# Second elimination chain: row from the unscaled pivot row and a signed root, roots taken four at a time

## Chip, cores and metric

One Trainium2 chip, 8 cores on two dies (cores 0 to 3 and 4 to 7). All cores run the same program, each on 256 of the 2 x 1024 tokens. The metric is the device time in microseconds of the slowest core.

## The reference

Only what matters here is shown. The first layer rotates `x` in the column space of `P`, by a 64x64 rotation; the second is a modulated transformer block.

```python
U, _ = jnp.linalg.qr(P)                  # P: 288 x 64
R = expm(skew(silu(cond) @ W.T + b))     # one 64 x 64 rotation per batch entry
z = jnp.einsum('btn,nd->btd', x, U)
x = x + jnp.einsum('btd,nd->btn', jnp.einsum('btd,bde->bte', z, R) - z, U)
...                                      # adaLN attention and MLP of width 1152
```

The kernel never forms the QR. It factors the 64x64 matrix `Z = P^T P` by elimination (the first chain), and eliminates a second matrix `M`, the top 64 rows of `P` plus or minus the triangular factor of `Z` (the second chain). The sign of each pivot of `M` picks plus or minus. Both chains give `W_sb`, out of which the rotation of all tokens is made.

## The kernel before

**Stages.** Until about 134 us the two chains run on VectorE, with all the work that needs no chain beside them: loads, the modulation vector, the matrix exponential, splits of fp32 weights into two fp16 parts on ScalarE, and products of the weights with `x` on TensorE. After the chains come the rotation, q, k and v, 32 slots of attention (L1428, L1013, L1442), the projection and the MLP.

**The chains in time.** 64 pivots are done in 8 blocks of 8 (`BLK`). A block takes 11 slots (`CYCLE`): 8 slots for its pivots and 3 for the trip to the next block. The second chain runs the same pattern `M_LAG` = 4 slots later. A pivot of the first chain is: reciprocal of the pivot (`z_pivot`, L1625), outer product (`z_product`, L1634), subtraction (`z_subtract`, L1644). A pivot of the second is: three instructions for the row `w_rows` (L1654, L1661, L1667), reciprocal (L1673), product (L1681), subtraction in the next slot (L1697). ScalarE gives it the square root of the reciprocal pivot (`root`, L715) and the pivot row of the first chain scaled by it (`r_row`, L722), one of each in every slot.

**The trips.** At the end of block b of the first chain TensorE turns its columns (L1079 and L1081, which needs `z_scaled`), VectorE copies them (`keep_z_rows`, L1708), TensorE updates `Z` (L1086, L1087), VectorE spreads the next block over a mask (L1597), TensorE broadcasts it (`rep_z`, L1066), and VectorE loads it (L1610). ScalarE copies two more columns (`own_z`, L701) and the second chain has the same trip: `w_rows` of its last pivot, L1092, L1094 (needs `m_scaled`, L1714), L1718, L1098, L1099, L1597, `rep_m` (L1070), L1620, with `own_m` on ScalarE (L709, L710).

**Order.** Each engine runs an order that is written out by hand; a wait holds all that stands behind it. TensorE's order for a block is: `beside_elimination(b)`, `update_z(b)`, `rep_z(b+1)`, `update_m(b)`, `rep_m(b+1)`. Between them stand fixed numbers of useful passes (`gap`, table `GAPS`) and of dummy matmuls of 128x128 (`keep_clock`, L1298, table `CHAIN_IDLE`), which keep its clock up. `rep_m(b+1)` so stands ahead of all that TensorE does beside block b+1, and ahead of `update_z(b+1)`. ScalarE's side work hangs on slots too: `own_z(4)`, a part of `scale_w1` and then `keep_z0(0)` follow each other, and TensorE waits for `keep_z0(0)` in `coordinates(1)` (L1132), ahead of `update_m(3)`. GpSimd turns the roots into `W_plus` once a block (`inverse_rows`, L544 and on).

Of the kernel before, what the change touches and what calls it, by code (L numbers as in the profile page):

```python
# [91 lines left out]
def build(nc, x_own, x_t, cond_t, P, P_t, W_fold, b_fold, w_mod, b_mod_cols, b_mod, w_qkv, b_qkv, g_q, g_k,  # L92
          w_proj, b_proj, w1, b1_cols, w2, b2, out):
    with ExitStack() as ctx:
# [174 lines left out]
        z_root, z_prod_ok, z_sub_ok, r_row_ok, z_scaled_ok = sem("z_root"), sem("z_prod_ok"), sem("z_sub_ok"), sem("r_row_ok"), sem("z_scaled_ok")  # L269
# [1 line left out]
        m_repped, m_loaded, m_rest_ok, sign_ok, m_row_ok = sem("m_repped"), sem("m_loaded"), sem("m_rest_ok"), sem("sign_ok"), sem("m_row_ok")
# [418 lines left out]
        def _(act):  # L690
# [25 lines left out]

            def r_row(s):

                b, k = divmod(s, BLK)
                act.wait_ge(z_root, s + 1)  # L720
                act.wait_ge(z_own, b + 1)
                act.activation(r_rows[:, b % 2, k, k:BLK + 1], z_blk[:, b % Z_SLOTS, k, k:BLK + 1], ACT.Copy,  # L722
                               scale=inv_root[:, s:s + 1]).then_inc(r_row_ok, 1)
# [869 lines left out]
        def _(dve):  # L1593
# [53 lines left out]
            def m_positive(s):  # L1647

                k = s % BLK
                wait_column(dve, m_loaded, m_sub_ok, s)  # L1650
                if k == 0:
                    dve.wait_ge(m_own, s // BLK + 1)
                row = m_blk[:, k, k:BLK + 1]
                dve.scalar_tensor_tensor(out=m_pos[:, k:BLK + 1], in0=m_blk[:, k, k:k + 1].broadcast_to([D, BLK + 1 - k]), scalar=0.0, in1=row,  # L1654
                                         op0=ALU.is_ge, op1=ALU.mult)

            def m_remainder(s):

                b, k = divmod(s, BLK)
                dve.wait_ge(r_row_ok, s + 1)  # L1660
                dve.tensor_tensor(m_rest[:, k:BLK + 1], r_rows[:, b % 2, k, k:BLK + 1], m_blk[:, k, k:BLK + 1], ALU.subtract).then_inc(m_rest_ok, 1)  # L1661

            def m_row(s):

                k = s % BLK
                dve.wait_ge(m_rest_ok, s + 1)
                dve.scalar_tensor_tensor(out=w_rows[:, k, k:BLK + 1], in0=m_pos[:, k:BLK + 1], scalar=2.0, in1=m_rest[:, k:BLK + 1],  # L1667
                                         op0=ALU.mult, op1=ALU.add).then_inc(m_row_ok, 1)
# [505 lines left out]
```

## Time and profile before

| | us |
|---|---|
| median of 3 runs (lowest to highest) | 236.46 (234.92 to 237.31) |
| the profiled execution | 236.36 |
| its span, slowest core (core 4) | 234.5 |
| spans of the 8 cores | 229.8 to 234.5 |
| mean granted TensorE clock of the cores | 0.78 to 0.838 of full |

The profiled execution is 1.9 us longer than the span of its slowest core, and 0.1 us below the median. Times in the rows are from the start of the span of core 4. Engines are PE (TensorE matmul), PEld (its weight loads), DVE (VectorE), ACT (ScalarE), POOL (GpSimd). A row of the order in time gives start, length, engine, line, instruction, output and inputs with shapes, the count, and in brackets the idle time ahead of it with what ended it.

### The profile page before, as it was taken

To read this page: it belongs to the slowest core of one execution; us is meant where nothing else is said; L and a number is where in the kernel's file an instruction comes from. 1 tells how busy PE (TensorE), PEld (TensorE's weight loads), DVE (VectorE), ACT (ScalarE), POOL (GpSimd) and SP (SyncE) were. 2 spreads that over 40 slices of the span, in tenths; PEclk is the share of its full clock that TensorE was granted. 3 is DMA by queue.
4 is the path that set the end of the run, shared out by engine and by line. 5 is a ranking of instruction groups with operands and counts; after the bars stand their busy time and mean duration, and the time that the engine had idled before them with its cause. 6 is when DMAs were issued, how large, how long until landed. Compare 5 with 4: busy or idle time off the path is not lost.

```text
span 234.5 us, 4831 instructions; the slowest of 8 cores (229.8 to 234.5 us)
## 1 busy us (share of the span) xinstructions
PE 202.5 (86%) x1521; PEld 127.9 (55%) x1521; DVE 154.4 (66%) x799; ACT 131.3 (56%) x364; POOL 68.6 (29%) x159
## 2 busy tenths in 40 slices
PE   1909999999984998899999997979989996796894
PEld 1805869766561553456666554645334331785783
DVE  0793695569897757568778639799887512278662
ACT  2731573399999539834445325683768887013420
POOL 2770065000079704130101103234444661014000
PEclk9985555899997555555555598599999999589999
DMA  1999999989397789730002000000000000000001
GB/s 23 188 243 312 207 231 263 193 67 260 79 268 56 27 62 115 85 39 4 1 0 19 3 0 0 1 0 3 3 0 4 0 6 4 6 0 0 3 0 52
DMA packets 9125, 16.57 MB, mean 71 GB/s; under 512 B 2110, under 2 KB 6887, under 8 KB 8808
## 3 DMA queue, kind: packets, MB, share of 16 engines
q1 hardware_dynamic: 7592, 13.48, 28.2%
q0 software_dynamic: 1504, 2.73, 9.8%
q8 instruction: 14, 0.23, 0.4%
q14 instruction: 15, 0.12, 0.2%
HBM read 12.43 MB, written 0.29 MB: 54 GB/s over the span
## 4 chain that ended last, share of the span: by engine, by line
PE 54%; ACT 16%; DVE 11%; issue 9%; DMA 6%; SPq 1%; POOL 1%; POOLq 0%; ACTq 0%; DVEq 0%
PE ps L1208 9%; PE ps L1298 7%; DMA a_mod<-in_w_mod 6%; PE ps L1442 4%; PE ps L1588 3%; PE ps L1109 3%; PE ps L1580 3%; PE ps L1428 2%; PE ps L1267 2%; ACT a_prob L1013 2%; DVE a L1864 2%; PE ps L1211 2%; PE ps L1542 2%; PE ps L1261 2%; PE ps L1368 1%
## 5 line engine op out<-in xcount | busy, mean ns | idle before, releaser
L1298 PE MATMUL ps<-ident 128*128 128x128 f32 x230 | 41.2, 336 | 0.0
L1298 PEld LDWEIGHTS ps<-ident 128*128 128x128 f32 x230 | 35.9, 239 | 4.8 <-issue 4.1
L1013 ACT ACTIVATE a_prob<-ps 128x1024 f32<-128x1024 f32 x32 | 31.4, 1027 | 10.2 <-PE ps L1428 10.2
L1208 PE MATMUL ps<-a_wh,a_x 128*128 128x288 f16 x72 | 24.4, 409 | 0.0
L1442 PE MATMUL ps<-a_prob,a_x 128*32 128x256 f32 x256 | 20.2, 391 | 1.0 <-POOL a_x L649 0.8
L726 ACT ACTIVATE a<-ps 128x288 f32<-128x288 f32 (+7 forms) x28 | 10.4, 387 | 14.2 <-PE ps L1551 7.9
L722 ACT ACTIVATE r_rows<-z_blk,inv_root 64x9 f32<-64x9 f32 (+3 forms) x64 | 18.3, 287 | 0.0
L715 ACT ACTIVATE inv_root<-z_rcp 64x1 f32<-64x1 f32 x64 | 12.5, 195 | 10.1 <-DVE z_rcp L1625 9.7
L1644 DVE SCALAR_TENSOR_TENSOR z_blk<-z_prod,z_rcp,z_blk 64x63 f32<-64x63 f32 (+6 forms) x56 | 14.8, 265 | 0.9
L1208 PE MATMUL ps<-a_wh,a_prob 128*128 128x288 f16 x36 | 14.8, 410 | 0.0
L1428 PE MATMUL ps<-a_mod 64*128 64x256 f16 x128 | 13.7, 273 | 0.8 <-DVE a_mod L1936 0.6
L1697 DVE SCALAR_TENSOR_TENSOR m_blk<-m_prod,m_rcp,m_blk 64x64 f32<-64x64 f32 (+6 forms) x56 | 13.9, 248 | 0.4
L1654 DVE SCALAR_TENSOR_TENSOR m_pos<-m_blk 64x9 f32<-64x9 f32 (+7 forms) x63 | 10.1, 161 | 4.1 <-ACT m_blk L710 3.0
L1667 DVE SCALAR_TENSOR_TENSOR w_rows<-m_pos,m_rest 64x9 f32<-64x9 f32 (+7 forms) x63 | 10.8, 172 | 2.2
L1634 DVE TENSOR_TENSOR z_prod<-z_blk 64x63 f32<-64x63 f32 (+6 forms) x56 | 10.9, 194 | 1.9 <-ACT z_blk L701 1.9
L1708 DVE COPY z_rows<-ps 8x192 f32<-8x192 f32 x7 | 2.4, 344 | 14.1 <-PE ps L1081 14.1
L1208 PEld LDWEIGHTS ps<-a_wh,a_x 128*128 128x128 f16 x72 | 8.4, 124 | 5.2 <-issue 1.2
L1109 PE MATMUL ps<-a_mod,silu 96*32 96x288 f32 x36 | 6.2, 687 | 5.4 <-DMA a_mod<-in_w_mod 5.4
L1625 DVE RECIPROCAL z_rcp<-z_blk 64x1 f32<-64x1 f32 x64 | 9.7, 152 | 1.1
L1681 DVE TENSOR_TENSOR m_prod<-m_blk,w_rows 64x64 f32<-64x64 f32 (+6 forms) x56 | 10.4, 186 | 0.0
L1673 DVE RECIPROCAL m_rcp<-w_rows 64x1 f32<-64x1 f32 x63 | 9.6, 152 | 1.1
L544 POOL TENSOR_TENSOR inv_sq<-inv_root 64x8 f32<-64x8 f32 x8 | 3.1, 387 | 24.0 <-ACT inv_root L715 23.9
(331 smaller groups left out, 476.9 us busy)
## 6 DMA issues: line engine op xcount, KB each, us to landing
a_prob<-in_W_fold SPq DMA_DIRECT2D x1, 2304.0 KB, 26.8
a_mod<-in_w_mod SPq DMA_DIRECT2D x1, 1944.0 KB, 13.2
a_prob<-in_w SPq DMA_DIRECT2D x1, 1296.0 KB, 6.5
a_x<-in_x_own SPq DMA_DIRECT2D x1, 1152.0 KB, 31.9
a_mod<-in_w SPq DMA_DIRECT2D x1, 1152.0 KB, 14.3
a_x<-in_x_t SPq DMA_DIRECT2D x1, 1024.0 KB, 15.2
a_w<-in_w_qkv SPq DMA_DIRECT2D x1, 864.0 KB
a_w<-a_prob POOLq DMA_DIRECT2D x3, 216.0 KB, 6.1
```

The costliest lines, as they stand in the source:

```text
L715: act.activation(inv_root[:, s:s + 1], z_rcp[:, s:s + 1], ACT.Sqrt).then_inc(z_root, 1)
L722: act.activation(r_rows[:, b % 2, k, k:BLK + 1], z_blk[:, b % Z_SLOTS, k, k:BLK + 1], ACT.Copy, scale=inv_root[:, s:s + 1]).then_inc(r_row ...
L1013: act.activation(prob[:, n % SLOTS, :], ps[:, slot:slot + 2, :].rearrange("p a q -> p (a q)"), ACT.Exp, scale=HD ** -0.5).then_inc(exp_don ...
L1109: mm = pe.matmul(ps[32 * g:32 * g + 32, bank, 0:H], silu[:, k, :], w_mod_sb[:, k, H * blk:H * blk + H], start=(k == 0), stop=(k == NC - 1) ...
L1208: pe.matmul(to, xs[:, c, tokens], w[:, c, cols], start=(pas == 0), stop=False)
L1298: pe.matmul(ps[:, bank, 0:P128], ident[:, :], ident[:, :], start=True, stop=True)
L1428: mm = pe.matmul(ps[:, 2 * (n % 2) + e, OWN * h:OWN * h + OWN], k_op[rows, 2 * u + h, tile(t)], q_op[rows, 2 * u + h, :], start=True, stop ...
L1442: mm = pe.matmul(ps[32 * h:32 * h + 32, 4 + u // 2, OWN * (u % 2):OWN * (u % 2) + OWN], v_op[:, t, HG * u + h, :], prob[:, n % SLOTS, at:a ...
L1634: dve.tensor_tensor(z_prod[:, 0:n, 0:n + 2], blk[:, k + 1:BLK, k:k + 1].broadcast_to([D, n, n + 2]), blk[:, k:k + 1, k + 1:BLK + 2].broadc ...
L1644: dve.scalar_tensor_tensor(out=rest, in0=z_prod[:, 0:n, 0:n + 2], scalar=z_rcp[:, s:s + 1], in1=rest, op0=ALU.mult, op1=ALU.subtract, reve ...
L1667: dve.scalar_tensor_tensor(out=w_rows[:, k, k:BLK + 1], in0=m_pos[:, k:BLK + 1], scalar=2.0, in1=m_rest[:, k:BLK + 1], op0=ALU.mult, op1=A ...
L1697: dve.scalar_tensor_tensor(out=rest, in0=m_prod[:, 0:n, 0:n], scalar=m_rcp[:, s:s + 1], in1=rest, op0=ALU.mult, op1=ALU.subtract, reverse1 ...
```

## The change

The second chain's row is scaled by the root of the pivot instead of the first chain's row being scaled by its inverse; this leaves all quotients of the second chain as they are. ScalarE takes the roots of the pivots themselves, four in one instruction (`half_roots`, in the slots of pivots 3 and 7), and the inverse roots of a block in one (`inverse_roots`). VectorE joins the sign of the second chain's pivot with the root by bit operations (`m_sign`), and one instruction makes the row (`m_row`). `M_LAG` goes from 4 to 5, and VectorE's order within a slot is new: `z_product` for the next pivot stands last, `keep_z_rows` and the loads stand ahead of `m_reciprocal` and `m_product`. The tables of gaps and dummies stay.

```diff
-M_LAG = 4
+M_LAG = 5
+HALF = BLK // 2
+SIGN_BIT = -(1 << 31)
...
-                pool.wait_ge(z_root, BLK * b + BLK)
+                pool.wait_ge(z_root, b + 1)
...
-            def root(s):
...
-            def r_row(s):
...
+            def half_roots(b, half):
+
+                cols = slice(HALF * half, HALF * half + HALF)
+                act.wait_ge(z_rcp_ok, BLK * b + HALF * half + HALF)
+                act.wait_ge(z_sub_ok, subs(BLK * b + HALF * half + HALF - 2))
+                wait(act, q_ok, BLK * (b - 1))
+                act.activation(roots[:, b % 2, cols], diagonal_of(b)[:, cols], ACT.Sqrt).then_inc(roots_ok, 1)
+
+            def inverse_roots(b):
+                cols = slice(BLK * b, BLK * b + BLK)
+                act.wait_ge(z_rcp_ok, BLK * b + BLK)
+                act.activation(inv_root[:, cols], z_rcp[:, cols], ACT.Sqrt).then_inc(z_root, 1)
...
-                if z_step_of(slot) is not None:
-                    root(z_step_of(slot))
-                if slot > 0 and z_step_of(slot - 1) is not None:
-                    r_row(z_step_of(slot - 1))
+                if k in (HALF - 1, BLK - 1) and b < BLOCKS:
+                    half_roots(b, k // HALF)
+                if k == BLK and b < BLOCKS:
+                    inverse_roots(b)
...
-            def m_positive(s):
...
-            def m_remainder(s):
...
+            def m_sign(s):
+
+                b, k = divmod(s, BLK)
                 wait_column(dve, m_loaded, m_sub_ok, s)
+                dve.wait_ge(roots_ok, 2 * b + k // HALF + 1)
+                dve.tensor_scalar(q_signed[:, k:k + 1].bitcast(I32), m_blk[:, k, k:k + 1].bitcast(I32), SIGN_BIT, roots[:, b % 2, k:k + 1].bitcast(I32),
+                                  ALU.bitwise_and, ALU.bitwise_or).then_inc(q_ok, 1)
+
+            def m_row(s):
...
+                dve.wait_ge(q_ok, s + 1)
+                dve.scalar_tensor_tensor(out=w_rows[:, k, k:BLK + 1], in0=m_blk[:, k, k:BLK + 1], scalar=q_signed[:, k:k + 1],
+                                         in1=z_blk[:, b % Z_SLOTS, k, k:BLK + 1], op0=ALU.mult, op1=ALU.add).then_inc(m_row_ok, 1)
...
             z_pivot(0)
+            z_product(0)
             for slot in range(CHAIN_SLOTS):
...
                 if before is not None and before < D - 1:
                     m_subtract(before)
                 if zs is not None:
-                    z_product(zs)
-                if go:
-                    m_positive(ms)
-                    m_remainder(ms)
-                    m_row(ms)
-                if zs is not None:
                     z_subtract(zs)
                 if go:
-                    m_reciprocal(ms)
-                    m_product(ms)
+                    m_sign(ms)
+                    m_row(ms)
                 if z_trip == 0:
                     keep_z_rows(b)
...
                 if z_step_of(slot + 1) is not None:
                     z_pivot(z_step_of(slot + 1))
+                if go:
+                    m_reciprocal(ms)
+                    m_product(ms)
+                if z_step_of(slot + 1) is not None:
+                    z_product(z_step_of(slot + 1))
                 if m_trip == 0:
                     keep_m_rows(bm)
```

## Rows read from the trace of the kernel before

**Rows 1.** Page: busy time of the engines; granted TensorE clock, 40 slices of 5.9 us.

```profile
PE 202.5 (86%) x1521; PEld 127.9 (55%) x1521; DVE 154.4 (66%) x799; ACT 131.3 (56%) x364; POOL 68.6 (29%) x159
...
PEclk9985555899997555555555598599999999589999
```

**Rows 2.** Order in time, TensorE, blocks 6 and 7: the last broadcast, the chains' end.

```profile
124.51 0.47 PE L1070 MATMUL ps<-m_mask,ones 64*64 64x64 f32 x2
...
133.53 0.47 PE L1348 MATMUL ps<-ident,W_sb 64*64 64x64 f32 x2
```

**Rows 3.** Order in time, TensorE: where it waited in blocks 2 to 5.

```profile
56.97 0.30 PE L1086 MATMUL ps<-z_rows 8*64 8x40 f32 x2 [0.59 <-DVE z_rows L1708]
...
68.58 0.30 PE L1086 MATMUL ps<-z_rows 8*64 8x32 f32 x2 [0.91 <-DVE z_rows L1708]
...
73.98 0.60 PE L1132 MATMUL ps<-a_x,p_h 128*64 128x512 f16 x1 [3.31 <-ACT z0T L726]
...
92.06 0.38 PE L1092 MATMUL ps<-ident,w_rows 64*8 64x64 f32 x2 [0.78 <-DVE w_rows L1667]
...
99.13 0.69 PE L1263 MATMUL ps<-ident,scaled_i 64*64 64x128 f32 x2 [0.67 <-ACT a_expm L726]
```

**Rows 4.** Order in time, VectorE: one slot of both chains in block 2.

```profile
52.37 0.28 DVE L1697 SCALAR_TENSOR_TENSOR m_blk<-m_prod,m_rcp,m_blk 64x64 f32<-64x64 f32 x1
...
52.68 0.16 DVE L1654 SCALAR_TENSOR_TENSOR m_pos<-m_blk 64x8 f32<-64x8 f32 x1
...
52.95 0.16 DVE L1667 SCALAR_TENSOR_TENSOR w_rows<-m_pos,m_rest 64x8 f32<-64x8 f32 x1
53.04 0.21 DVE L1644 SCALAR_TENSOR_TENSOR z_blk<-z_prod,z_rcp,z_blk 64x8 f32<-64x8 f32 x1
...
53.25 0.18 DVE L1681 TENSOR_TENSOR m_prod<-m_blk,w_rows 64x49 f32<-64x49 f32 x1
...
53.47 0.27 DVE L1697 SCALAR_TENSOR_TENSOR m_blk<-m_prod,m_rcp,m_blk 64x49 f32<-64x49 f32 x1
```

**Rows 5.** Order in time, VectorE: trip from block 5 to 6.

```profile
104.27 0.35 DVE L1708 COPY z_rows<-ps 8x192 f32<-8x192 f32 x1 [1.46 <-PE ps L1081]
...
107.23 0.15 DVE L1667 SCALAR_TENSOR_TENSOR w_rows<-m_pos,m_rest 64x2 f32<-64x2 f32 x1
...
107.72 0.16 DVE L1714 TENSOR_TENSOR m_scaled<-m_blk,m_rcp 64x8 f32<-64x8 f32 x1
```

**Rows 6.** Order in time, TensorE: the turns of that trip; the next block's.

```profile
107.97 0.38 PE L1092 MATMUL ps<-ident,w_rows 64*8 64x64 f32 x2
108.16 0.41 PE L1094 MATMUL ps<-neg_eye,m_scaled 64*8 64x64 f32 x2
...
122.28 0.38 PE L1092 MATMUL ps<-ident,w_rows 64*8 64x64 f32 x2
```

**Rows 7.** Order in time, VectorE: a reduction of `w_sum`; a slow subtraction in block 4.

```profile
27.99 0.73 DVE L1730 TENSOR_REDUCE w_sum<-a_w 128x32 f32<-128x576 f32 x1
...
74.14 1.34 DVE L1644 SCALAR_TENSOR_TENSOR z_blk<-z_prod,z_rcp,z_blk 64x48 f32<-64x48 f32 x1
```

**Rows 8.** Page: ScalarE's instructions for the second chain.

```profile
L722 ACT ACTIVATE r_rows<-z_blk,inv_root 64x9 f32<-64x9 f32 (+3 forms) x64 | 18.3, 287 | 0.0
L715 ACT ACTIVATE inv_root<-z_rcp 64x1 f32<-64x1 f32 x64 | 12.5, 195 | 10.1 <-DVE z_rcp L1625 9.7
```

**Rows 9.** Order in time, ScalarE: the first and last of the stretch without idle time.

```profile
45.04 0.19 ACT L701 ACTIVATE z_blk<-ps 64x16 f32<-64x16 f32 x1 [6.28 <-DVE z_mask L1597]
...
72.04 0.18 ACT L701 ACTIVATE z_blk<-ps 64x16 f32<-64x16 f32 x1
72.11 1.15 ACT L726 ACTIVATE a_mod<-a_mod 96x1152 f32<-96x1152 f32 x1
```

**Rows 10.** Order in time, TensorE: eight dummy matmuls at half and at full clock.

```profile
30.55 2.07 PE L1298 MATMUL ps<-ident 128*128 128x128 f32 x8
...
50.30 1.16 PE L1298 MATMUL ps<-ident 128*128 128x128 f32 x8
```

More of the change, by code:

```diff
@@ L239, in build @@
         z_blk = sb("z_blk", [D, Z_SLOTS, BLK, BLK + 2])
-        r_rows = sb("r_rows", [D, 2, BLK, BLK + 1])
+        roots, q_signed = sb("roots", [D, 2, BLK]), sb("q_signed", [D, BLK])
         m_blk = sb("m_blk", [D, BLK + 1, BLK + 1])
@@ L243, in build @@
         inv_root, inv_sq = sb("inv_root", [D, D]), sb("inv_sq", [D, 2, BLK])
-        w_rows, m_pos, m_rest = sb("w_rows", [D, BLK, BLK + 1]), sb("m_pos", [D, BLK + 1]), sb("m_rest", [D, BLK + 1])
+        w_rows = sb("w_rows", [D, BLK, BLK + 1])
         z_prod, m_prod = sb("z_prod", [D, 7, 9]), sb("m_prod", [D, 8, 8])
@@ L268, in build @@
         z_own, z_masked, z_repped, z_loaded, z_rcp_ok = sem("z_own"), sem("z_masked"), sem("z_repped"), sem("z_loaded"), sem("z_rcp_ok")
[L269 removed]
+        z_root, z_prod_ok, z_sub_ok, roots_ok, z_scaled_ok = sem("z_root"), sem("z_prod_ok"), sem("z_sub_ok"), sem("roots_ok"), sem("z_scaled_ok")
         z_turned, z_rows_ok, z_updated, m_own, m_masked = sem("z_turned"), sem("z_rows_ok"), sem("z_updated"), sem("m_own"), sem("m_masked")
[L271 removed]
+        m_repped, m_loaded, q_ok, sign_ok, m_row_ok = sem("m_repped"), sem("m_loaded"), sem("q_ok"), sem("sign_ok"), sem("m_row_ok")
         m_rcp_ok, m_prod_ok, m_sub_ok, m_scaled_ok, m_turned = sem("m_rcp_ok"), sem("m_prod_ok"), sem("m_sub_ok"), sem("m_scaled_ok"), sem("m_turned")
@@ L710, in own_m, with diagonal_of @@
                 act.activation(m_blk[:, 0:BLK, BLK], N[:, cols], ACT.Copy).then_inc(m_own, 1)
-            def root(s):
-                act.wait_ge(z_rcp_ok, s + 1)
-                act.activation(inv_root[:, s:s + 1], z_rcp[:, s:s + 1], ACT.Sqrt).then_inc(z_root, 1)
-            def r_row(s):
[L719 to L723, printed above, removed]
+            def diagonal_of(b):
+                return z_blk[:, b % Z_SLOTS, :, :].rearrange("p a j -> p (a j)")[:, 0:BLK * (BLK + 2):BLK + 3]
+            def half_roots(b, half):
[8 more added lines that the diff above has]
+                act.activation(inv_root[:, cols], z_rcp[:, cols], ACT.Sqrt).then_inc(z_root, 1)
             def copy(to, src, signal, scale=1.0):
@@ L1645, in z_subtract @@
                                          op0=ALU.mult, op1=ALU.subtract, reverse1=True).then_inc(z_sub_ok, 1)
-            def m_positive(s):
-                k = s % BLK
+            def m_sign(s):
+                b, k = divmod(s, BLK)
                 wait_column(dve, m_loaded, m_sub_ok, s)
-                if k == 0:
[L1652 to L1655, printed above, removed]
-            def m_remainder(s):
[L1659 to L1668, printed above, removed]
+                dve.wait_ge(roots_ok, 2 * b + k // HALF + 1)
+                dve.tensor_scalar(q_signed[:, k:k + 1].bitcast(I32), m_blk[:, k, k:k + 1].bitcast(I32), SIGN_BIT, roots[:, b % 2, k:k + 1].bitcast(I32),
+                                  ALU.bitwise_and, ALU.bitwise_or).then_inc(q_ok, 1)
+            def m_row(s):
+                b, k = divmod(s, BLK)
+                if k == 0:
+                    dve.wait_ge(m_own, b + 1)
+                dve.wait_ge(q_ok, s + 1)
+                dve.scalar_tensor_tensor(out=w_rows[:, k, k:BLK + 1], in0=m_blk[:, k, k:BLK + 1], scalar=q_signed[:, k:k + 1],
+                                         in1=z_blk[:, b % Z_SLOTS, k, k:BLK + 1], op0=ALU.mult, op1=ALU.add).then_inc(m_row_ok, 1)
             def m_reciprocal(s):
```

## The prediction

> **What bounds the kernel now.** I read the page's busy times and clock first [rows 1]: TensorE is busy 86% of the span, the other engines 29% to 66%, and the granted clock is at half, the 1.2 GHz level, through slices 13 to 22, some 76 to 134 us. Then the order in time of TensorE to the end of the chains: the last broadcast is at 124.51 and `W_sb` is turned at 133.53 [rows 2]. What follows is the same chain of work whatever came before, 101.0 us of span. So the change is worth what it does to 133.53, and the question is who sets that.
>
> TensorE's own waits answer it [rows 3]. In blocks 2 to 7 I find only these of over half a microsecond: 0.59 and 0.91 for `z_rows`, 3.31 for ScalarE's copy `z0T`, 0.78 for `w_rows`, 0.67 for ScalarE in the exponential. Everywhere else TensorE goes from instruction to instruction, through useful passes and dummies whose number is fixed, and VectorE is the one that waits (1.46 us for the turned columns in the trip to block 6 [rows 5]). So from `rep_m(b)` to `update_z(b)` TensorE sets the pace, and between `update_z(b)` and `rep_m(b+1)` the two engines are nearly even: the last row of the second chain starts at 107.23 and TensorE takes it at 107.97 [rows 5, 6]. A shorter VectorE slot gains nothing there; a later `rep_m` costs in full.
>
> **VectorE's step.** The change removes three instructions of a pivot and adds two. Two prices of order come from one slot [rows 4]. An instruction that needs nothing of the one ahead starts about 0.07 us before that one ends (0.16 long, next start 0.09 later). One that needs its result starts 0.04 after its end (0.18 long, next start 0.22 later). The old slot is 53.47 - 52.37 = 1.10 us. The new row starts with a chain: subtract, sign, row, reciprocal, each needing the one before. `m_row` has a column as its scalar, as L1644 has: 0.21 long at 64x8, where L1667 with a constant is 0.16. `m_sign` also reads a column and is not in the trace: between 0.15 and 0.21, I take 0.20, since the column decides. Start to start: subtract to sign 0.33 (behind `z_subtract`), sign to row 0.24, row to reciprocal 0.25, to product 0.08, to the next subtract 0.23: 1.13 us. At the low price of both it is 1.03. So a slot is -0.07 to +0.03 us, and I count 0 for it.
>
> The page "VectorE: DVE Perf Modes" of the Trainium skill, section "Rules for kernel authors", says of chained operations to minimise their count and not their semaphores. By it a slot with eight instructions for nine would come to 1.10 x 8/9 = 0.98 us, an estimate by that page. The rows above speak against it here, as a neighbour that depends costs 0.11 us more than one that doesn't. Even 0.98 would not change the sum, since TensorE sets the pace.
>
> **The trip, one slot later.** With a lag of 5, four second-chain steps instead of three stand between `z_rows` and the last row. Old, that stretch is 107.23 - 104.27 = 2.96 us. New, I walk it with the prices above; the mask and the load still wait for TensorE for part of it: 4.4 us (4.2 at the low price). The row starts at 104.27 + 4.4 = 108.7, so L1092 at 108.9 instead of 107.97. `m_scaled` follows the row by 0.45 (old 107.72 - 107.23 = 0.49), ends at 109.3, and L1094 moves from 108.16 to 109.3: 1.15 us; 0.9 at the low price. Behind it `m_rows`, the update, the mask and `rep_m` are bound by TensorE and move with it. I take 1.1 for each trip to blocks 5, 6 and 7. Trip to block 1: the turned row now comes behind one reduction of 0.73 us [rows 7] that stood behind it before, so 1.1 plus part of that: 1.4. Trip to block 2, at full clock: 1.0.
>
> **Where VectorE was late.** TensorE waited 0.59 and 0.91 for `z_rows` in blocks 2 and 3 [rows 3]; now it arrives later itself and these waits go: -0.5 and -0.8. In trip 2 to 3 nothing was spare: +1.3.
>
> **ScalarE.** It has no idle time from 45.04 to past 73 us [rows 9], and L722 and L715 take 18.3 + 12.5 us of busy time [rows 8]; overlap taken off, a pair is about 0.28 us of it, so some 4.6 us go in this stretch for 0.7 us of new roots. Then `own_z(4)` no longer starts late. But it waits for the mask, and behind it stand the 1.15 us copy [rows 9] and `z0T`. `z_rows` was copied 0.4 before 68.58 [rows 3], at 68.2; with it at 68.2 + 2.4 = 70.6 the mask comes at 71.7, `own_z` at 71.9, `z0T` at 73.0, TensorE resumes at 73.7 instead of 73.98. The row needed next comes at 70.6 + 4.4 = 75.0 and L1092 at 75.3, as before. VectorE has slow instructions there, one of 1.34 us for about 0.26 [rows 7]; they were hidden and now may fall on the path: 0 to 2 us, I take 0.2. So the delay of 2.4 us at `z_rows(3)` is down to 0.3 at `rep_m(4)`.
>
> **Later blocks.** In the trip to block 5 the wait for `own_z` stays, since the splits of `w2` ahead of it stay: +1.1 with the lag. TensorE's 0.67 us wait for the exponential [rows 3] loses 0.5, as ScalarE's queue there is shorter. Then +1.1 and +1.1. In the last block TensorE takes 9.0 us from `rep_m(7)` [rows 2] and VectorE's eight slots, at about 1.0 each, 8.0: nothing back.
>
> **Sum**, as delay of the end of the chains: `rep_m(1)` 1.4, `rep_m(2)` 2.4, `z_rows(2)` 1.9, `rep_m(3)` 3.2, `z_rows(3)` 2.4, `rep_m(4)` 0.3, `rep_m(5)` 1.4, exponential -0.5, `rep_m(6)` 2.0, `rep_m(7)` 3.1, end 3.1 us. Against the profiled execution of 236.36 (0.1 below the median): 239.5 us, 1.3% slower. The other additions are hidden: GpSimd gets its inverse roots up to two slots later, and `W_plus` of a block is needed only three blocks on or at the end, five slots after the last root; if that cover went it would cost its five small operations once.
>
> **Rivals.**
> *Clock stays up (faster).* Place: TensorE at 70.7 to 74. The clock fell right after the 3.31 us without work [rows 1, 3]. If that gap shrinks to about 1 us and the clock holds at its 2.4 GHz level, blocks 4 to 6 are bound by VectorE. At full clock a block takes 68.58 - 56.97 = 11.6 us [rows 3], at half clock 122.28 - 107.97 = 14.3 [rows 6]; 2.7 a block, some 7 us over the four from 74 to 134 with the exponential's own chain against it: 239.5 - 7 = 232.5. It decides from about 3 us regained, that is, if the clock outlives block 4. Against it: these blocks have no dummies, VectorE and ScalarE leave TensorE waiting at full clock, and the new waits for the later row stand there too. The page "TensorE: Matmul & The Clock Gate" of the Trainium skill, section "The HAM clock gate", says that activity releases the throttle and idleness brings it back; by it closing the gap is a gain of this size. The trace agrees that the fall follows idleness, but the long half-clock stretch without idle time shows that being busy in these rows does not raise it. Chance 0.20.
> *Cheap trips.* The low prices hold and the slow VectorE instructions stay hidden: 0.3 less in each of seven trips, 237.3. Chance 0.16.
> *Clock falls earlier (slower still).* The new waits of 0.7 to 1 us in blocks 1 to 3 drop the clock there. Eight dummies take 2.07 us at half and 1.16 at full clock [rows 10], so a stretch of 5 us grows by up to 4; with the clock back in between about 2.5: 242. Chance 0.16.
> *The change doesn't act.* The bit operation could be turned into something longer, or ScalarE's work stay the critical one: near 236.4. Chance 0.03.
> The forecast: 0.45, itself 238 to 241.
>
> **Numbers.** 1%, or 2.4 us, is about what a measurement of this kernel can tell from no change. Faster by that: 0.20 of the clock rival and a little of the rest, 0.21. Within: cheap trips, no effect, and the lower end of the forecast, 0.27. Slower: 0.52. The range 233.8 to 242.2 cuts off part of either clock rival.
>
> **What would show it.** In the trace after: L1708 to the last L1092 of a trip grows from 3.7 to about 4.6 us at half clock, and TensorE gets waits for `w_rows` in nearly every trip; VectorE's full slot stays within 0.1 us of 1.10 with eight instructions; `m_sign` is 0.15 to 0.21 us; the gap before the second half of `coordinates` shrinks from 3.3 to about 1 us; the granted clock falls near 74 us all the same. If the clock is up at 90 us, or if L1092 finds its row ready in most trips, the forecast is wrong.

## The result and the profile after

The changed kernel takes 241.69 us (median of 4 runs, 240.77 to 242.62) against 236.36 us (4 runs, 234.92 to 237.31) for the kernel before: ratio 1.0238, 95% interval 1.0184 to 1.0292. It is slower by 5.3 us, where 3.1 were forecast. Some executions of any kernel here are some per cent longer, at a lower granted clock on one die; the ratios leave these out, while the medians count every run. The profiled execution took 242.45 us; its slowest core is core 6 with a span of 240.7.

The page of the kernel after (busy times, granted clock in slices of 6.0 us, then its groups of instructions: busy us and mean ns of one, idle time ahead of them and what ended most of it):

```profile
PE 200.3 (83%) x1521; PEld 124.6 (52%) x1521; DVE 151.8 (63%) x736; ACT 116.3 (48%) x260; POOL 68.4 (28%) x159
...
PEclk9965569979795555555555699769999999889999
...
L1666 DVE SCALAR_TENSOR_TENSOR w_rows<-m_blk,q_signed,z_blk 64x9 f32<-64x9 f32 (+7 forms) x63 | 15.0, 238 | 7.5 <-ACT m_blk L712 4.8
...
L1657 DVE TENSOR_SCALAR q_signed<-m_blk,roots 64x1 int32<-64x1 int32 x63 | 12.7, 202 | 1.3
...
L1097 PE MATMUL ps<-ident,w_rows 64*8 64x64 f32 x14 | 2.5, 272 | 9.9 <-DVE w_rows L1666 9.9
```

Against [rows 1], ScalarE has 15 us less work and VectorE 2.6 less, and the time is longer all the same. The clock is at half in slices 12 to 21 (the first is slice 0), some 72 to 132 us; before it was some 76 to 134. New is the last row: TensorE now waits 9.9 us in all for `w_rows`, in each of seven trips. A new name stands in the first group: `w_rows` waited 4.8 us for ScalarE's `m_blk`.

VectorE's slot in block 2 on the same core 6, in order of time (start, length); it answers to [rows 4]:

```profile
49.89 0.28 DVE L1696 SCALAR_TENSOR_TENSOR m_blk<-m_prod,m_rcp,m_blk 64x64 f32<-64x64 f32 x1
...
50.22 0.20 DVE L1657 TENSOR_SCALAR q_signed<-m_blk,roots 64x1 int32<-64x1 int32 x1
50.46 0.22 DVE L1666 SCALAR_TENSOR_TENSOR w_rows<-m_blk,q_signed,z_blk 64x8 f32<-64x8 f32 x1
...
51.01 0.26 DVE L1696 SCALAR_TENSOR_TENSOR m_blk<-m_prod,m_rcp,m_blk 64x49 f32<-64x49 f32 x1
```

From subtraction to subtraction it is 1.12 us, with eight instructions for nine; the old slot was 1.10. Sign to row, where the second needs the first, is 0.24 from start to start. The Trainium skill's page "VectorE: DVE Perf Modes", section "Rules for kernel authors", advises to minimise the number of chained operations and not the semaphores between them; at these sizes the trace does not agree, as an instruction less bought nothing (1.12 us for 1.10).

The trip from block 5 to 6 on core 4, the core that was shown of before: VectorE first, then TensorE [rows 5, 6].

```profile
105.54 0.34 DVE L1707 COPY z_rows<-ps 8x192 f32<-8x192 f32 x1 [3.07 <-PE ps L1086]
...
109.97 0.21 DVE L1666 SCALAR_TENSOR_TENSOR w_rows<-m_blk,q_signed,z_blk 64x2 f32<-64x2 f32 x1
...
110.40 0.16 DVE L1713 TENSOR_TENSOR m_scaled<-m_blk,m_rcp 64x8 f32<-64x8 f32 x1
```

```profile
110.23 0.38 PE L1097 MATMUL ps<-ident,w_rows 64*8 64x64 f32 x2 [0.92 <-DVE w_rows L1666]
110.62 0.38 PE L1099 MATMUL ps<-neg_eye,m_scaled 64*8 64x64 f32 x2
...
112.64 0.47 PE L1075 MATMUL ps<-m_mask,ones 64*64 64x64 f32 x2
...
125.68 0.38 PE L1097 MATMUL ps<-ident,w_rows 64*8 64x64 f32 x2 [0.93 <-DVE w_rows L1666]
```

From `z_rows` to the last row it is now 4.43 us (2.96 before), and from `z_rows` to L1097 4.69 us (3.70). At L1097 VectorE is the one that comes last: TensorE waited 0.92 us for it, and before not at all.

Because each core has its own waits for loads, I read the chains on all eight cores. Each block is cut in two at TensorE: the **trip** T, from the turn of the first chain's rows to the next `rep_m`, and the **stay** S, from there to the next turn. T34 is the trip from block 3 to block 4, S4 the stay in block 4. Means over the eight cores of the profiled execution, in us, worked out from the starts of these matmuls in the order in time; the last column is when `W_sb` is turned. The rows under the first two are the experiments of the next section.

```
                 T01  S1   T12  S2   T23  S3   T34  S4   T45  S5   T56  S6   T67  S7   end
before            9.4  9.6  8.0  5.7  6.7  5.5 12.4  8.3  8.4  8.3  6.8  7.4  6.7  8.7 132.1
after            11.0  8.9  8.4  5.8  7.2  5.9 12.3  8.3  9.7  6.9  7.8  7.4  7.9  9.0 136.5
before_lag5      10.8 10.1  8.0  5.5  7.0  6.4 12.0  8.4  9.4  7.3  7.6  7.4  7.4  8.6 135.7
before_lag5_own  10.7  9.9  8.0  5.5  6.9  5.5 11.5  8.3  9.4  7.2  7.6  7.5  7.5  8.7 134.2
own_early        11.1  9.4  8.4  5.7  7.1  5.5 11.4  8.3  9.7  7.0  7.9  7.5  7.9  9.0 135.7
lag4              9.8  9.5  7.3  5.5  6.6  5.6 16.3  8.3  8.6  7.0  6.7  7.5  6.6  9.0 134.1
lag4_pairs        9.7  9.8  7.5  5.5  6.0  5.0 15.7  8.3  8.6  6.9  6.8  7.4  6.7  9.1 132.7
after_late       11.0  9.9  8.3  5.7  7.5  5.8  9.3  9.6  9.7  6.9  7.9  7.4  7.9  9.1 135.4
before_lag3       9.2  8.8  9.8  6.5  5.6  5.9 12.7  8.7  7.3  9.3  6.3  8.1  6.8  8.7 133.4
lag4_late         9.4  8.7  8.5  5.8  6.0  5.0 10.2 12.3  8.6  7.0  6.8  7.5  6.8  9.0 131.2
before_w          9.5  9.1  7.4  5.5  7.1  6.2 14.2  8.3  8.4  8.3  6.8  7.4  6.7  8.5 133.3
before_late_w     9.2  8.6  9.3  6.0  6.6  5.7 10.6  9.8  8.4  8.3  6.7  7.4  6.7  8.6 132.2
lag4_late_w       9.4  9.0  8.0  5.6  6.0  5.0 12.4  9.2  8.6  7.0  6.8  7.5  6.8  9.1 130.1
lag4_after_z0     9.3  8.4  8.8  5.9  6.0  5.0  8.2  8.7  8.6  9.0  6.9  7.5  6.8  8.9 128.0
```

T45 to T67 differ little from core to core. S1 and T12 do: where TensorE's clock or a load is late, S1 is 12.7 or T12 12 to 13 us on single cores, and a difference of 1 us in their means says nothing. T12 is one: it is 7.1 to 7.5 us on seven cores of before and 13.3 on the eighth, and 8.3 to 8.5 on all eight of after, so it grew by about 1.2 though the mean shows 0.4. After the chains every core of before needs 99.5 to 101.0 us, every core of after 99.5 to 100.1. So the whole loss is in the chains: 4.4 us in the mean of the cores. The slowest core adds to it: core 6 of after ends its chains 7.1 us later than the latest of before (140.7 against 133.6).

### The profile page after: what moved, and what is told of

Its sections match the earlier page's. It is cut to its first block, busy times and chain, and to the rows that moved or that the text cites. A ratio compares the mean times of both kernels' runs of the same rounds, so it can differ in the third digit from the quotient of the medians.

```text
span 240.7 us, 4679 instructions; the slowest of 8 cores (234.2 to 240.7 us)
## 1 busy us (share of the span) xinstructions
PE 200.3 (83%) x1521; PEld 124.6 (52%) x1521; DVE 151.8 (63%) x736; ACT 116.3 (48%) x260; POOL 68.4 (28%) x159
## 4 chain that ended last, share of the span: by engine, by line
PE 39%; SPq 23%; DVE 21%; issue 6%; ACT 5%; DMA 4%; POOL 1%; POOLq 0%; ACTq 0%; DVEq 0%
SPq L390 8%; PE ps L1213 7%; SPq L376 5%; PE ps L1447 4%; DMA a_mod<-in_w 4%; PE ps L1593 3%; PE ps L1585 3%; DVE w_rows L1666 2%; PE ps L1190 2%; PE ps L1433 2%; SPq L395 2%; PE ps L1421 2%; SPq L401 2%; ACT a_prob L1018 2%; SPq L374 2%
## 5 line engine op out<-in xcount | busy, mean ns | idle before, releaser
L1303 PE MATMUL ps<-ident 128*128 128x128 f32 x230 | 40.2, 330 | 0.0
L1303 PEld LDWEIGHTS ps<-ident 128*128 128x128 f32 x230 | 34.7, 231 | 5.0 <-issue 4.3
L1213 PE MATMUL ps<-a_wh,a_x 128*128 128x288 f16 x72 | 23.4, 394 | 0.0
L1666 DVE SCALAR_TENSOR_TENSOR w_rows<-m_blk,q_signed,z_blk 64x9 f32<-64x9 f32 (+7 forms) x63 | 15.0, 238 | 7.5 <-ACT m_blk L712 4.8
L1649 DVE SCALAR_TENSOR_TENSOR z_blk<-z_prod,z_rcp,z_blk 64x63 f32<-64x63 f32 (+6 forms) x56 | 14.2, 254 | 0.2
L1213 PE MATMUL ps<-a_wh,a_prob 128*128 128x288 f16 x36 | 14.1, 393 | 0.0
L1657 DVE TENSOR_SCALAR q_signed<-m_blk,roots 64x1 int32<-64x1 int32 x63 | 12.7, 202 | 1.3
L731 ACT ACTIVATE a_expm<-ps 64x128 f32<-64x128 f32 (+1 forms) x14 | 3.7, 263 | 14.9 <-PE ps L1272 13.9
L1097 PE MATMUL ps<-ident,w_rows 64*8 64x64 f32 x14 | 2.5, 272 | 9.9 <-DVE w_rows L1666 9.9
L1114 PE MATMUL ps<-a_mod,silu 96*32 96x288 f32 x36 | 4.9, 602 | 5.6 <-DMA a_mod<-in_w_mod 5.6
L1447 PEld LDWEIGHTS ps<-a_prob,a_x 128*32 128x32 f32 x256 | 5.1, 108 | 8.1 <-issue 4.4
## 6 DMA issues: line engine op xcount, KB each, us to landing
a_x<-in_x_t SPq DMA_DIRECT2D x1, 1024.0 KB, 15.3
```

The source lines that it names most:

```text
L731: act.activation(to, src, ACT.Copy, scale=scale).then_inc(signal, 1)
L1213: pe.matmul(to, xs[:, c, tokens], w[:, c, cols], start=(pas == 0), stop=False)
L1303: pe.matmul(ps[:, bank, 0:P128], ident[:, :], ident[:, :], start=True, stop=True)
L1447: mm = pe.matmul(ps[32 * h:32 * h + 32, 4 + u // 2, OWN * (u % 2):OWN * (u % 2) + OWN], v_op[:, t, HG * u + h, :], prob[:, n % SLOTS, at:a ...
L1649: dve.scalar_tensor_tensor(out=rest, in0=z_prod[:, 0:n, 0:n + 2], scalar=z_rcp[:, s:s + 1], in1=rest, op0=ALU.mult, op1=ALU.subtract, reve ...
L1657: dve.tensor_scalar(q_signed[:, k:k + 1].bitcast(I32), m_blk[:, k, k:k + 1].bitcast(I32), SIGN_BIT, roots[:, b % 2, k:k + 1].bitcast(I32), ...
```

## The experiments

Each kernel ran beside runs of the kernel before on the same chip, whose median was between 235.45 and 236.26 us. The time of a kernel is that of its slowest core, and it turned out to depend on one late core in eight; so beside each time stands its **median core**, the median span over all cores of all its runs. That is 231.9 to 232.3 for the kernel before beside all of these, and 236.7 for the changed kernel.

### Which part costs: the lag, or the new row

**before_lag5** is the kernel before with a lag of five.

```
-M_LAG = 4
+M_LAG = 5
```

> The kernel before with M_LAG = 5 and nothing else. Theory A: the trip is later in all seven blocks and own_m stands behind the w1 copies, with no relief for ScalarE: 241 to 245. Rival B (the step): no change, 236.4 within 0.7. Rival C: 238 to 242 by a lower clock only, without waits for w_rows.

Measured: 240.77 us, ratio 1.0233 (1.0175 to 1.0290), median core 235.8. That is all but 0.05% of the changed kernel's ratio, without the new row, the new roots or the new order. Every trip whose length is steady is longer: T01 by 1.4 us, T45 by 1.0, T56 by 0.8, T67 by 0.7. Theory A had 241 to 245, and the time is just under that; the waits for `w_rows` that it named are there in six or seven trips of every core, and rival C's number, 238 to 242, was to come without them. To each of the last three trips the new row adds another 0.2 to 0.5. At the end of the chains the lag alone costs 3.6 of the 4.4 us. The 0.8 left is less than S1 differs by (10.1 and 8.9), so what the row costs is known from these trips only.

**lag4** is the changed kernel with the lag put back.

```
-M_LAG = 5
+M_LAG = 4
```

> The changed kernel with M_LAG back at 4; own_m then stands ahead of the side work of slot 3 again. Theory A (the later trip of the second chain, plus own_m(3) behind ScalarE's w1 copies, make the loss): both go and ScalarE's relief stays, 232.5 to 236 us, at or below the kernel before; TensorE's waits for w_rows fall from 9.5 to under 3 us. Rival B (VectorE's new step is dearer by its chain of dependent instructions): nearly all of the loss stays, 239 to 242. Rival C (TensorE's clock): 238 to 242 with the clock as low as in the changed kernel.

Measured: 238.75 us, ratio 1.0091 (1.0030 to 1.0152), median core 233.4: between the numbers of A and B. It is in the range of rival C, the clock; but the mean granted clock over the cores of the profiled executions is 0.81 for before and after alike, and what is long here is a wait. The trips are back (T45 8.6, T56 6.7, T67 6.6), but T34 is 16.3. On core 2, ScalarE and VectorE in order of time:

```profile
58.58 0.20 ACT L723 ACTIVATE roots<-z_blk 64x4 f32<-64x4 f32 x1
...
67.99 1.16 ACT L875 ACTIVATE w_h<-a_mod 128x1152 f16<-128x1152 f32 x1 [9.21 <-DMA a_mod<-in_w]
71.36 1.15 ACT L875 ACTIVATE w_h<-a_mod 128x1152 f16<-128x1152 f32 x1
74.72 0.19 ACT L723 ACTIVATE roots<-z_blk 64x4 f32<-64x4 f32 x1
```

Between the two sets of roots of block 3 ScalarE waits 9.2 us for the load of the first MLP weight and then scales it, and VectorE stands at `m_sign`. On core 1, where the load was earlier, VectorE lost 5.25 us:

```profile
66.90 0.20 DVE L1657 TENSOR_SCALAR q_signed<-m_blk,roots 64x1 int32<-64x1 int32 x1 [5.25 <-ACT roots L723]
```

So the lag of five had a use for roots taken behind this load: it gives the second four another slot. It pays for that in every trip.

### Where the early trips lost more than forecast

**own_early** and **before_lag5_own** keep `own_m` in slot 3 at a lag of five, in the changed kernel and in the one before. The condition `k == M_LAG - 1` had moved it to slot 4, behind the scalings of slot 33.

```
-                if k == M_LAG - 1 and 0 < b < BLOCKS:
+                if k == M_LAG - 2 and 0 < b < BLOCKS:
                     own_m(b)
```

> The changed kernel with own_m(b) one slot earlier in ScalarE's order, ahead of the side work of slot 3 (the w1 copies and their wait for the load), lag 5 kept. Theory A: VectorE's wait for m_blk in block 3 (2.6 to 4.8 us) falls under 0.5 us and 1.5 to 3.5 us of the time go, 238 to 240; the waits for w_rows stay at 8 to 10 us. Rivals B and C: within 0.7 us of 241.7.

> The kernel before with M_LAG = 5 and own_m(b) kept in slot 3, ahead of the side work. Theory A: 1 to 3 us below before_lag5, 240 to 243, so the lag by itself costs 4 to 6 us. Rival B: 236.4 within 0.7.

Why it matters shows on ScalarE of the changed kernel, core 6, and behind it on VectorE:

```profile
61.21 0.21 ACT L723 ACTIVATE roots<-z_blk 64x4 f32<-64x4 f32 x1 [0.43 <-DVE z_rcp L1630]
65.87 1.16 ACT L875 ACTIVATE w_h<-a_mod 128x1152 f16<-128x1152 f32 x1 [4.46 <-DMA a_mod<-in_w]
66.94 1.15 ACT L731 ACTIVATE w_l<-a_mod 128x1152 f16<-128x1152 f32 x1
68.00 0.15 ACT L711 ACTIVATE m_blk<-ps 64x8 f32<-64x8 f32 x1
68.05 0.16 ACT L712 ACTIVATE m_blk<-ps 64x8 f32<-64x8 f32 x1
```

```profile
68.25 0.22 DVE L1666 SCALAR_TENSOR_TENSOR w_rows<-m_blk,q_signed,z_blk 64x9 f32<-64x9 f32 x1 [4.81 <-ACT m_blk L712]
```

ScalarE reached the scalings early, waited 4.46 us for the load, and two copies of 0.15 us stood behind. The other cores wait 1.1 to 3.3 us for `m_blk` there. In before_lag5, core 4 shows the same in the old code:

```profile
66.92 0.16 DVE L1654 SCALAR_TENSOR_TENSOR m_pos<-m_blk 64x9 f32<-64x9 f32 x1 [6.92 <-ACT m_blk L710]
```

Measured: own_early 241.26 us, ratio 1.0237 (1.0187 to 1.0287), median core 236.4, where 238 to 240 was expected. The wait for `m_blk` is gone and T34 fell from 12.3 to 11.4, but on six cores `m_sign` now waits 0.5 to 3.2 us for the second four roots, and 0.8 us of chain did not show in the time. before_lag5_own: 238.43 us, ratio 1.0115 (1.0049 to 1.0181), median core 233.8. That is below the 240 to 243 expected, though the step from before_lag5, 2.3 us in time and 2.0 in median core, is inside the expected 1 to 3. By the median core, half of the lag's loss in the old code is this place (2.0 of 3.9 us); by the end of the chains it is 1.5 of 3.6. In the new code the roots take it over.

**after_late** and **lag4_late** move the scalings of the two weights behind these roots, at a lag of five and of four (`M_LAG = 4` for the second).

```
-WEIGHT_SLOTS = (33, 34, 35, 36, 37, 39, 41, 48, 49, 52)
+WEIGHT_SLOTS = (37, 38, 39, 41, 42, 43, 44, 48, 49, 52)
```

> The changed kernel as it is, five slots behind, with the same scalings moved to the same later side slots: the copies of M and N for block 3 (own_m(3), in slot 4 of the block) are then no longer behind them. Theory A (about 1 to 2 us of the loss is the wait of m_row for m_blk behind the scalings and the load; the rest is the trip that comes a slot later): the 1.1 to 4.8 us wait of w_rows for m_blk is gone, the stretch from z rows to rep_m(4) falls from 12.3 to about 11 us, and the time is 238 to 240 us. Rival B (the lag costs everything and the wait for m_blk is cover for the same trip): that stretch stays within 0.5 us of 12.3 and the time within 1 us of the changed kernel's.

Measured: 242.50 us, ratio 1.0271 (1.0173 to 1.0368), median core 236.1; the time that was expected, 238 to 240, is missed. T34 fell by 3.0 us, more than expected, S4 grew by 1.3, and the chains end 1.1 us earlier. The rest of the way is longer by about as much (two of the eight cores need 105 us after the chains; below). With five slots the steady trips stay as long as they were: T01 11.0, T45 9.7, T56 and T67 7.9.

> The changed kernel with the second chain four slots behind again, and the seven scalings of the first MLP weight and the four of the projection weight moved on ScalarE from side slots 33 to 37, 39 and 41 to side slots 37, 38, 39, 41, 42, 43 and 44, so that block 3's second four roots stand ahead of them. Theory A (with a lag of four, what costs is only that these four roots stand behind the scalings and their wait for the weight's load): the stretch from the turn of block 3's z rows to rep_m(4) falls from 16.3 us (mean of the cores at lag four) to 10 to 11.5 us, VectorE's wait for roots in m_sign is gone, and the time is 232 to 235.5 us, below the kernel before. Rival B (other work pays: the copy of z0T, the exponential's rounds and the projection are pushed later by the later scalings): that stretch falls, but later stretches grow, and the time is 236.5 us or more.

Measured: 236.46 us, ratio 1.0014 (0.9972 to 1.0057), median core 231.4; no gain in time, where A had 232 to 235.5. T34 came down from 16.3 to 10.2, as theory A has it, and S4 went up from 8.3 to 12.3, as the rival has it, though not for the work it named. The waits of TensorE on core 1 (us in total, times, longest):

```profile
PE ps L1190 <- DMA a_wh<-a_w: 5.0, 1, 5.0
...
PE ps L1137 <- ACT z0T L731: 4.6, 1, 4.6
```

The second is the gap of 3.31 in [rows 3] that I had followed. The first stands in neither the kernel before nor the changed one: TensorE now comes to `basis_weights(0)` ahead of the DMAs that complete its weight.

**lag4_pairs** takes the roots two at a time, in slots 1, 3, 5 and 7, at a lag of four; the count that `m_sign` waits for follows.

```
-HALF = BLK // 2
+HALF = 2
-                if k in (HALF - 1, BLK - 1) and b < BLOCKS:
+                if k < BLK and k % HALF == HALF - 1 and b < BLOCKS:
-                dve.wait_ge(roots_ok, 2 * b + k // HALF + 1)
+                dve.wait_ge(roots_ok, BLK // HALF * b + k // HALF + 1)
```

> The changed kernel with a lag of four slots and the roots taken two at a time (in slots 1, 3, 5 and 7 of each block) instead of four at a time, the scalings where they were. Theory A (it is the tie of four roots to slot 7, behind four slots of scalings, that makes block 3 slow at lag four): the first pair that the second half of the block needs is ready two slots earlier, the stretch from z rows of block 3 to rep_m(4) falls from 16.3 to 12 to 13.5 us, and the time is 235 to 237 us. Rival B (ScalarE's wait for the weight's load, in slot 33, holds every root after it alike, so pairs gain nothing): the stretch stays above 15 us, and the time at 238 to 240 us.

Measured: 240.71 us (237.01 in the profiled execution), ratio 1.0241 (1.0189 to 1.0292), median core 233.2. T34 fell only from 16.3 to 15.7: the rival's side. On core 0 the pairs of slots 5 and 7 start at 65.49 and 68.94, behind the weight scalings that begin at 62.11, since the load's wait stands in slot 33, ahead of both. It was the place in the queue, not the number of roots in one instruction.

### Is less lag better still?

> The kernel before with the second chain three slots behind the first instead of four; nothing else is changed. Theory A (every slot of lag is worth one slot of VectorE in each trip in which TensorE waits for w_rows last, by the same mechanism as the loss at five): each of the trips 1 to 2, 4 to 5, 5 to 6 and 6 to 7 gets 0.5 to 1.2 us shorter or, where z_rows or the replication of the first chain ends the wait instead, stays; the time is 231 to 235 us. Rival B (four slots was where the other chain's trip takes over as the one that ends last; the lag costs only above it): every trip stays within 0.3 us and the time is 235.5 to 237.5 us. Rival C (the scaled row of ScalarE is not ready one slot earlier: m_rest waits for r_rows in many slots): above 238 us.

The edit is `M_LAG = 3` in the kernel before. Measured: 242.95 us in the median of four runs, but these are 237.67, which is the profiled one, and 241.46 to 245.41 with granted clocks down to 0.73 on single cores; so there is no ratio (median core 234.4), and how much slower it is stays open. That it is not in A's 231 to 235 is clear. T45 fell by 1.1, to 7.3, as theory A has it. It was given back at once in block 5, where TensorE now stood for the exponential (core 0):

```profile
98.79 0.69 PE L1263 MATMUL ps<-ident,scaled_i 64*64 64x128 f32 x2 [2.15 <-ACT a_expm L726]
...
113.25 0.68 PE L1261 MATMUL ps<-a_expm,scaled_i 64*64 64x128 f32 x2 [0.72 <-ACT a_expm L726]
```

S5 is 9.3 for 8.3 and S6 8.1 for 7.4. The first of these waits is 2.1 to 2.2 us on all eight cores, for at most 1.0 before. So in blocks 5 and 6, with three slots the exponential ends last, and with five, by the waits for `w_rows`, the second chain's row does. Rival C's waits for `r_rows` are small: the kernel before has those in block 3 too, and new is one of 0.7 us near 98 us on all eight cores.

### What the new row is worth when its surroundings fit

**lag4_late_w** adds one move to lag4_late; **before_w** makes this move alone in the kernel before, and **before_late_w** both moves there.

```
             inverse_rows(1)
 
+            low_w()
             pool.wait_ge(fold_loaded, 16)
...
-            low_w()
             inverse_rows(2)
```

> The changed kernel with a lag of four slots and the later scalings (lag4_late), and one more move: GpSimd issues the two accumulating DMAs that complete the half-precision input weight (a_wh) before it waits for the folded angles, not after; the weight's halves are there at about 47 us, the DMAs were issued at 65 us and landed at about 82 us, where TensorE stood 5 us for them. Theory A (in lag4_late the gain of the shorter trips only ended in this wait, and the late roots of block 4 with it): TensorE's wait at basis_weights(0) is gone, the stretch from rep_m(4) to the turn of block 4's z rows falls from 12.3 us (mean of the cores) to 8.5 to 9.5, the mean span of the cores falls from 231.6 to 228 to 230 us, and the time is 231.5 to 234 us. Rival B (the DMA engines are busy to 0.93 to 1.0 between 54 and 74 us whatever is issued first: what a_wh gains, the first MLP weight and the gates lose, and the waits only change their name): mean span within 0.7 us of 231.6, time 235 to 237 us.

> The kernel before with only GpSimd's two accumulating DMAs moved ahead of its wait for the folded angles: a control for lag4_late_w. Theory A (in the kernel before nothing waits for a_wh for long, since block 3's trip ends late anyway): the time is within 1 us of 235.7 us. Rival B (the earlier DMAs delay the first MLP weight, whose landing ScalarE waits for in slot 33): slower by 1 us or more.

> The kernel before with both moves of the surroundings, the later scalings on ScalarE and the earlier DMAs on GpSimd: against lag4_late_w only the second chain's row and the roots differ, at the same lag of four. Theory A (the new row with its roots is no faster than the old one once both lags are four: 8 VectorE instructions for 9, but two dependent ones in a row, and 0.2 us more in each trip): its time is within 1 us of lag4_late_w's. Rival B (ScalarE, relieved of 63 scaled rows and 48 single roots, carries the gain): it is slower than lag4_late_w by 1.5 us or more, as the scalings of the old rows queue behind the weight's scalings.

Measured: lag4_late_w 238.92 us, ratio 1.0061 (1.0006 to 1.0117), but median core 231.3; before_w 237.61 us, ratio 1.0075 (1.0050 to 1.0101), median core 233.6; before_late_w 236.03 us, ratio 0.9979 (0.9942 to 1.0017), median core 231.8. In lag4_late_w the wait for `a_wh` is gone and S4 is 9.2, as theory A has it; T34 rose from 10.2 to 12.4, as the rival has it. On core 6, TensorE:

```profile
72.85 0.60 PE L1137 MATMUL ps<-a_x,p_h 128*64 128x512 f16 x1 [7.89 <-ACT z0T L731]
```

The earlier DMAs delay the first MLP weight, and `z0T` stands behind its scalings. In before_w the same delay shows alone: ScalarE waits 2.0 to 6.1 us for this load on all eight cores (three of before didn't wait), T34 is 14.2 for 12.4, and the median core is 1.3 us longer. And before_late_w against lag4_late_w compares old and new row in the same surroundings. It was expected within 1 us in time and missed: it is 2.9 us faster, as its slowest core is, in the profiled execution, one whose clock stayed low (last section). By the median core it is 0.5 us behind, and its chains end 2.1 us later. So while that load is in the way, the new row and roots save about 2 us of chain on average and nothing in the time.

**lag4_after_z0** takes the load's wait out of the way of `z0T`.

```
-WEIGHT_SLOTS = (37, 38, 39, 41, 42, 43, 44, 48, 49, 52)
+WEIGHT_SLOTS = (40, 41, 42, 43, 44, 45, 49, 48, 51, 52)
```

> As lag4_late_w (the changed kernel, lag four, GpSimd's DMAs for a_wh early), but with all six scalings of the first MLP weight in side slots 40 to 45, behind the copy of z0T in slot 40, and those of the projection weight in 49 and of the second MLP weight in 48, 51 and 52. Theory A (what was left in lag4_late_w on the path of the chains is ScalarE's wait for the weight's load ahead of the copy of z0T, 2.8 to 7.9 us of TensorE): the stretch from the turn of block 3's z rows to rep_m(4) falls from 12.4 us (mean of the cores) to 8.5 to 9.5, the chains end at 126 to 128.5 us instead of 130.1, and the median core of all runs comes to 228 to 230 us. The time of the slowest core is another matter: if the clock of some core stays at its lower level for 20 us after the chains, as in cores 0 and 6 of lag4_late_w (4 to 5 us each), the time is 234 to 237 us; if not, 230.5 to 233. Rival B (the load's wait only moves on to block 4, where the roots of slot 43 and the exponential stand behind it): the stretches from rep_m(4) to rep_m(5) grow by what T34 loses, the chains end within 1 us of 130.1, and the median core stays at 231 us.

Measured: 234.96 us (13 runs) against 236.26 (17 runs), ratio 0.9915 (0.9866 to 0.9965), median core 227.4 for 232.1. It is 0.9% faster in time than the kernel before, a small difference whose interval leaves out 1, and 4.7 us in the median core; so it beats the changed kernel too. The chains end at 128.0, in the middle core at 126.9. TensorE on core 2:

```profile
67.58 0.28 PE L1097 MATMUL ps<-ident,w_rows 64*8 64x64 f32 x2 [0.70 <-DVE w_rows L1666]
...
85.31 0.38 PE L1097 MATMUL ps<-ident,w_rows 64*8 64x64 f32 x2 [1.06 <-DVE w_rows L1666]
92.93 0.69 PE L1268 MATMUL ps<-ident,scaled_i 64*64 64x128 f32 x2 [1.95 <-ACT a_expm L731]
```

No wait of over 0.6 us for `z0T` or `a_wh` is left on any core, T34 is 8.2, and what is late next is the exponential: S5 is 9.0, so a part of what the rival said. On six of the eight cores the clock now stands at its full level from 36 us or earlier until 68 or later, and from `rep_m(1)` to `rep_m(4)` the cores spend 5.7 us at half clock on average, where the kernel before spends 14.5; how much of the gain is the clock's was not isolated. Whether the old row would do as well in these surroundings was not tried.

## Why the prediction was right, and where it was off

The direction and the mechanism held; the size did not: 5.3 us for 3.1.

- **The slot.** Forecast 1.13 and counted as nothing; measured 1.12 on cores 4 and 6. `m_sign` was taken at 0.20 and is 0.202, `m_row` 0.22 for 0.21. Right.
- **The trip.** Forecast 4.6 us from `z_rows` to L1097 and 1.1 us later at each trip to blocks 5, 6 and 7; measured 4.69, and +1.3, +1.0 and +1.2 (T45, T56, T67). To block 1 forecast +1.4, measured +1.6; to block 2 +1.0, measured about +1.2 (T12, above); to block 3 +1.3 less the 0.5 of a wait that goes, measured +0.5 in the mean and +0.7 on core 4 (6.3 to 7.0). Right. before_lag5 shows that the lag makes most of it.
- **The wait for `w_rows`** in nearly every trip: seven times, 9.9 us in all. Right.
- **The exponential.** Forecast -0.5; S5 fell by 1.4. On core 4 two waits of TensorE were there before, 0.67 [rows 3] and 0.44 for a DMA, and none after; the second I had not counted. The reason given, ScalarE's shorter queue, is only one of two: with the old queue and a later TensorE (before_lag5) S5 is 7.3, with the short queue at the old lag (lag4) 7.0.
- **The end.** Forecast nothing back in the last block and the same way after the chains. S7 +0.3, and 99.8 us for 100.4 on average. Right.
- **The step that failed: "the delay of 2.4 us at `z_rows(3)` is down to 0.3 at `rep_m(4)`".** Summed over the columns up to T34, the mean core is 2.2 us late there. Its first half came true: TensorE's wait for `z0T` was 2.6 to 3.6 us on all eight cores and is 0 to 1.6 after. But the sentence "the row needed next comes at 75.0 and L1092 at 75.3, as before" was wrong. On core 4 L1097 comes at 76.61, and on cores 2 and 5 at 76.8 and 76.0, each behind a wait for `w_rows` of 2.5 us:

```profile
62.39 1.16 ACT L875 ACTIVATE w_h<-a_mod 128x1152 f16<-128x1152 f32 x1 [2.23 <-DMA a_mod<-in_w]
```

```profile
76.61 0.38 PE L1097 MATMUL ps<-ident,w_rows 64*8 64x64 f32 x2 [2.55 <-DVE w_rows L1666]
...
79.72 0.47 PE L1075 MATMUL ps<-m_mask,ones 64*64 64x64 f32 x2
```

  The same scaling started at 62.97 on this core before. So of the 4.6 us taken off ScalarE 0.6 showed there: then it stood for the load, 2.23 us here and 4.46 on core 6. And `rep_m(4)` keeps its distance from this scaling: it comes 15.2 to 15.4 us after it on all eight cores of before, whether ScalarE had waited for the load or not, 15.3 to 15.7 in before_w where the load is later, and 16.3 to 17.7 after. The forecast let this stretch follow `z_rows(3)` and gave it the relief; the runs show it following the load, and longer. One part of the longer is known: I had asked what `own_z` and `z0T` wait for in ScalarE's queue and not what `own_m` waits for. It follows the lag through `M_LAG - 1`, moved into slot 4 and so past the scalings of slot 33 and their wait. own_early and before_lag5_own show this place, lag4 its twin for the roots. Neither is all of it: own_early gives back 0.9 us of T34, after_late, which moves every scaling away, 3.0.
- **The slowest core.** I carried one core through. The mean core ends its chains 4.4 us later, of which this step is 1.9; the time grew by 5.3, and what is left belongs to the slowest core. The sum of 3.1 was for the mean; it did not allow for a late core at all. In the profiled execution that is core 6, whose ScalarE had the weight's load 3 to 5 us after the others (scalings from 65.87, the others from 60.8 to 62.8). Before, ScalarE came to this load so late on three of the cores (scalings from 61.7 to 63.8) that it didn't wait at all; that such a delay would have cost less then is argued, not shown.

Of the rivals, the clock that stays up did not come: it fell to the 1.2 GHz level between 68 and 77 us on all eight cores. "Cheap trips" did not either, and that the change had no effect is excluded. "Clock falls earlier" is not the mean core's loss: from `rep_m(1)` to `rep_m(4)` a core spends 14.9 us at half clock on average, and 14.5 before. But on core 6, which sets the time, it is 20.7 us, with two short falls near 50 and 63 us; so it may have a part in the excess of the slowest core, and no run isolates that.

## What to carry to other kernels

A lag between two interleaved chains is a price per round trip, not per kernel: most of one slot of 1.1 us on the engine that ends last was paid at each exchange whose length is steady. Where a constant places the work, list everything that its expressions move in every queue, and for each moved instruction what it now stands behind; a wait for a load in an in-order queue holds the smallest copy behind it. And work taken off an engine that is pinned to a load gained little before the load's wait was moved behind what others need; once it was, the new row at a lag of four was the fastest of all that were run, though the old row was not run there.

## What the hardware showed that I had not expected

**TensorE's clock did not always come back.** It rose to the 2.4 GHz level between 4 us before and 2 us after the end of the chains on all 16 cores of the kernels before and after. On 8 of the 112 profiled cores of all fourteen kernels it stayed at the 1.2 GHz level for some 24 us more, and these need about 105 us after the chains instead of 99 to 101: two each of after_late and lag4_late_w, one each of lag4, lag4_late, lag4_after_z0 and before_lag5_own. The last has the old row, so this is not a matter of the new one. Two cores of one execution of lag4_late_w, by stretches (PE, PEld, DVE, ACT, POOL busy us; then the granted clock); the first is core 0, the second core 2:

```profile
128.00:140.00 12.00, 11.92 (x47) 5.70 (x44) 2.99 (x14) 2.02 (x5) 1.22 (x5) 0.50 0.00 1
140.00:150.00 10.00, 10.00 (x40) 6.11 (x40) 8.60 (x25) 4.61 (x11) 1.63 (x3) 0.50 0.00 1
```

```profile
128.00:140.00 12.00, 10.54 (x60) 6.11 (x59) 7.13 (x20) 4.38 (x11) 2.55 (x3) 0.93 0.00 1
140.00:150.00 10.00, 9.43 (x73) 6.32 (x72) 8.33 (x24) 6.82 (x17) 2.00 (x2) 0.70 0.00 1
```

Core 0 was busy for 21.92 of 22 us and stayed slow, though a busy share is no like-for-like measure: at the lower clock each matmul takes longer, and it made 87 to core 2's 133. The Trainium skill's page "TensorE: Matmul & The Clock Gate", section "The HAM clock gate", says that activity releases the throttle; here 22 us of nearly unbroken activity did not. In four of the six executions with such a core it is the slowest one, and sets the time. In runs without a profile it can't be told from other late cores; over all runs of lag4_late_w, 13 of 96 cores are more than 3.5 us above the median core, and of the kernel before beside it 3 of 240. So its time is 7.6 us above its median core, where that of the kernel before is 3.6 above its own. What decides between the two I don't know; no run isolates it, and it stays open.

**Two accumulating DMAs took up to 18 us to land.** GpSimd issues the two for `a_wh`, 432 and 54 KB, at 65.28 on core 1 of lag4_late. They landed 8.9 and 16.3 us later, and TensorE went on at 82.31; on the eight cores the smaller took 8.1 to 17.7 us. The DMA engines of core 1 were fully busy from 54 to 64 us and 0.93 busy from 64 to 74. That this load is the reason is likely and not shown: no run isolates it.
